# A two-layer graph network on one core: target rows gathered and written plainly in the first stage, projection and last stage as one forward pass

## The chip, the cores and the metric

The kernel runs on one core of one Trainium2 chip. The metric is the device time of one execution in microseconds (us), as the median of three runs. A core has five engines that run side by side: TensorE (PE, with its weight loads as PEld), VectorE (DVE), ScalarE (ACT), GpSimd (POOL) and SyncE (SP). They are ordered among each other by semaphores alone; inside an engine, instructions run in program order. Transfers between the core's memory and HBM are done by DMA engines, on orders that SP, ScalarE or GpSimd issue.

## What is computed

There are 50000 nodes with 256 numbers each and 25000 edges from `src` to `dst`, sorted by `dst`. Both layers normalise the rows, apply a ReLU, compute a message per edge from its source row, sum the messages of the edges that share a target, and add the sums to the target rows. Only targets that have edges change; all other rows of the output are copies of `x`.

```python
h = jnp.maximum(_layernorm(x, axis=-1), 0.0)
x = x + _L0_gnn_ref(h, edge_attr_4, edge_attr_10, ..., src, dst)   # tensor products x radial factor, segment_sum over dst
h = jnp.maximum(_layernorm(x, axis=-1), 0.0)
x = x + _L1_gnn_ref(h, L1_gnn_W, L1_gnn_a, src, dst)               # 8 heads of attention over the edges of a target
...
# first layer: s0, s1, a0, a1 are the scalar and vector parts of source row and edge
out0 = alpha * (einsum('ei,io->eo', s0 * a0, w_00_0) + inv_sqrt3 * einsum('eim,em,io->eo', s1, a1, w_11_0))
out1 = alpha * (einsum('ei,io,em->eom', s0, w_01_1, a1) + einsum('eim,io->eom', s1 * a0[:, :, None], w_10_1))
messages = concatenate([out0, out1.reshape(-1, 192)], axis=1) * radial(edge_len_emb)      # radial: 10 -> 64 silu -> 1
agg = segment_sum(messages, edge_dst, num_segments=50000) / 4
# second layer
Wh = einsum('nf,hfd->hnd', h, W)
e = leaky_relu(s1[:, src] + s2[:, dst], 0.2)          # s1, s2: Wh times the two halves of a
ex = exp(e - segment_max(e, dst)[:, dst])
out = segment_sum(ex / segment_sum(ex, dst)[:, dst] * Wh[:, src], dst)
```

## The kernel before, in words

The edges are padded to 196 tiles of 128 edges; four tiles (G = 4) form a group, and there are 49 groups (NG). A tile has one edge per partition and the 256 features along the free axis. Since the edges are sorted, the edges of one target form a run; a run may go on over a tile's border, so that each tile passes a carry to the next.

The program is five blocks, one after the other, each with its own loops on all engines: `order_edges` (sorts if needed, and here only looks), `prepare` (weights, index columns, and the radial factor of each edge in 49 small rounds), `layer0`, `project`, `layer1`. I call the first two the head, and the others first stage, projection and last stage.

In all three stages GpSimd fetches 128 rows with one indirect DMA per tile (`gather_tile`, L555), VectorE computes means and variances (`statistics`, L563 to L574), ScalarE subtracts the mean and applies the ReLU (`relu_by_act`, L589) or VectorE does, and 1/sqrt(variance) comes from an Ln and an Exp on ScalarE (L602, L605) and three small steps on VectorE (`inverse_std`, L612 to L616).

*First stage* (`layer0`). The output tensor `nodes` is first filled with `x` by SP: 125 copies of 400 KB (`copy_nodes`, L122). Per group VectorE multiplies source rows with edge numbers (L702 to L709) and builds two 0/1 matrices `sel` by comparison (an edge belongs to the run that ends at this row; an edge takes the carry of the tile before). TensorE sums the products over runs (L726), multiplies the sums with the weights (L736, L738) and adds the carry by a product of `sel` with the message of the tile before (L745). ScalarE copies the sums (L765) and the message (L776) out of PSUM. GpSimd adds the message to `nodes` by an indirect DMA whose transfer accumulates in HBM (L657; `compute_op=ALU.add`); rows that don't end a run go to a spare row. GpSimd's order is: gather of group g+3, scatter of group g-3, in turns, four of each, and before them a wait for the message and for the copies of `nodes` that cover these targets.

*Projection* (`project`). Source rows of the new `nodes` are gathered, normalised, transposed on TensorE (L876), multiplied with the weights (L884, 264 columns: 256 features and a score for each of 8 heads), scaled and copied by ScalarE (L930), and stored to HBM by SP; the scores are transposed, and a running maximum over each run goes forward over the edges (L850) and is stored as well.

*Last stage* (`layer1`). The groups are taken backward, so that the maximum of a run, which stands at its last edge, can be passed back to all its edges by a second scan (L1046). Target rows are gathered, normalised, transposed (L1115) and multiplied for their scores (L1125); projected rows and maxima are loaded by SP. VectorE forms logits (L1054 to L1063), two 0/1 matrices (L1069), weighted rows (L1077) and quotients (L1084 to L1089); TensorE sums the weighted rows over runs (L1137) and adds the carry (L1148); ScalarE copies turned rows and sums (L1177, L1183) and takes exponentials (L1188). GpSimd adds the result to `nodes` by accumulating scatters (L1012) and gathers target rows of group j+3 in turns with them.

All loops but GpSimd's are hardware loops (`Fori`) over four groups.

## Time and profile before

| | us |
|---|---|
| median of three runs | 1753.43 (1748.14 to 1753.84) |
| the profiled execution | 1749.86 |
| its span | 1748.1 |
| POOL busy | 1324.2 (76%) |
| PE busy | 1441.5 (82%) |
| DVE busy | 1078.5 (62%) |
| ACT busy | 731.8 (42%) |
| mean granted TensorE clock | 0.77 of full speed |

The rows used are those of one profiled execution: a page with sums over the span, and answers of its trace. An engine's busy share counts its work; time in which an engine stands is put down to what released it. "Issue" is time in which the engine waited for nothing that the profile shows. TensorE's busy time depends on the granted clock, which has two levels, 1.2 and 2.4 GHz; a value of 0.89 is a mean over a stretch. The stages lie at 0 to 96 us (head), 96 to 778 (first stage), 778 to 1053 (projection) and 1053 to 1748 (last stage), split at the first gather of each.

### The profile page before, as it was taken

The page shows a single profiled execution, that of the slowest core. Times are in us where ns is not written, and L with a number is a line of the kernel's source. Part 1 is how long each engine was busy: PE and PEld are TensorE (multiplying, and loading weights), DVE is VectorE, ACT ScalarE, POOL GpSimd, SP SyncE. Part 2 cuts the span into 40 slices and gives each one's busy share as a digit, 9 for nine tenths or more (in the row PEclk, how much of TensorE's full clock was granted, in tenths as well). Part 3 has the DMA queues.
Part 4 walks back from the last instruction along what each step waited for, and adds up shares of the span by engine and source line. Part 5 has one row for each costly group of instructions (what it writes and reads, how often), then busy time and mean ns, then how long its engine had stood idle before and what let it go on. Part 6 is the DMA issues. An engine that isn't in the chain of part 4 may idle for free. (4 is left out here: it accounts for less than half of the span.)

```text
span 1748.1 us, 28648 instructions
## 1 busy us (share of the span) xinstructions
PE 1441.5 (82%) x7270; PEld 1233.8 (71%) x7270; DVE 1078.5 (62%) x3349; ACT 731.8 (42%) x2014; POOL 1324.2 (76%) x1044
## 2 busy tenths in 40 slices
PE   1928797778788888747999995999999967999994
PEld 1828687677777777635777774878888756887882
DVE  4347475556555565517999984675566665666662
ACT  1625354434434343324666662443334333333331
POOL 1656888888888888867777746688888888888887
PEclk9999889998888898878999995665555576555556
DMA  7989964444444444555777764465555565555655
GB/s 183 320 285 342 338 132 75 76 80 78 75 78 78 78 78 75 76 62 161 213 214 221 221 186 152 106 128 119 117 115 116 116 126 116 116 117 115 125 92 60
DMA packets 148708, 243.10 MB, mean 139 GB/s; under 512 B 21616, under 2 KB 125939, under 8 KB 146608
## 3 DMA queue, kind: packets, MB, share of 16 engines
q0 software_dynamic: 84672, 128.51, 40.7%
q1 hardware_dynamic: 63988, 114.06, 20.3%
q8 instruction: 16, 0.26, 0.1%
q14 instruction: 32, 0.26, 0.1%
HBM read 161.51 MB, written 133.78 MB: 169 GB/s over the span
## 5 line engine op out<-in xcount | busy, mean ns | idle before, releaser
L563 DVE BATCH_NORM_STATS2 layer_parts<-layer_rows 128x6 f32<-128x256 f32 x392 | 137.6, 413 | 433.1 <-DMA layer_rows<-x,index 238.1
L657 POOL DMA_INDIRECT nodes<-layer_msg,index x196 | 331.3, 1690 | 59.7 <-issue 51.8
L1012 POOL DMA_INDIRECT nodes<-layer_result,index x196 | 316.4, 1615 | 59.7 <-issue 59.1
L726 PEld LDWEIGHTS psum<-layer_sel,layer_prod 128*128 128x128 f32 x1568 | 234.1, 218 | 109.2 <-issue 61.4
L726 PE MATMUL psum<-layer_sel,layer_prod 128*128 128x128 f32 x1568 | 242.4, 305 | 82.4 <-DVE layer_prod L709 82.4
L555 POOL DMA_INDIRECT layer_rows<-nodes,index x196 | 239.3, 1221 | 72.9 <-issue 58.9
L555 POOL DMA_INDIRECT layer_rows<-x,index x196 | 212.5, 1084 | 77.6 <-issue 56.6
L555 POOL DMA_INDIRECT project_rows<-nodes,index x196 | 186.1, 949 | 68.7 <-issue 56.2
L1125 PEld LDWEIGHTS psum<-w_dst_sb,layer_turned 128*128 128x128 f32 x784 | 200.5, 314 | 38.8 <-issue 3.6
L1137 PE MATMUL psum<-layer_weighted,layer_sel 128*128 128x264 f32 x392 | 225.9, 676 | 0.2
L884 PE MATMUL psum<-w_c_sb,project_turned 128*128 128x264 f32 x784 | 211.9, 393 | 6.8 <-ACT project_turned L917 5.6
L589 ACT ACTIVATE layer_rows<-layer_rows,layer_minus_mean 128x256 f32<-128x256 f32 x392 | 166.5, 497 | 115.6 <-DVE layer_var_eps L574 115.6
L1148 PE MATMUL psum<-layer_total,layer_sel 128*128 128x264 f32 x392 | 198.6, 607 | 0.2
L745 PE MATMUL psum<-layer_msg,layer_sel 128*128 128x256 f32 x392 | 142.0, 447 | 45.0 <-ACT layer_msg L776 45.0
L765 ACT ACTIVATE layer_summed<-psum 128x512 f32<-128x512 f32 x196 | 117.1, 597 | 145.9 <-PE psum L726 145.7
L1177 ACT ACTIVATE layer_turned<-psum 128x256 f32<-128x256 f32 x196 | 75.3, 384 | 245.7 <-PE psum L1115 245.5
L738 PE MATMUL psum<-w_b_sb,layer_summed 128*128 128x64 f32 x1176 | 177.4, 291 | 0.0
L776 ACT ACTIVATE layer_msg<-psum 128x256 f32<-128x256 f32 x196 | 75.0, 383 | 220.7 <-PE psum L745 114.5
L1115 PE MATMUL psum<-ident,layer_rows 128*128 128x128 f32 x392 | 121.3, 412 | 50.8 <-ACT layer_rows L589 49.3
L738 PEld LDWEIGHTS psum<-w_b_sb,layer_summed 128*128 128x128 f32 x1176 | 161.6, 208 | 0.0
L1125 PE MATMUL psum<-w_dst_sb,layer_turned 128*128 128x8 f32 x784 | 159.1, 314 | 2.9 <-ACT layer_turned L1177 2.7
L884 PEld LDWEIGHTS psum<-w_c_sb,project_turned 128*128 128x128 f32 x784 | 134.3, 191 | 25.4 <-ACT project_turned L917 10.6
(135 smaller groups left out, 2285.8 us busy)
## 6 DMA issues: line engine op xcount, KB each, us to landing
nodes<-x SPq DMA_DIRECT2D x125, 400.0 KB, 6.9
wh_rows<-project_wh SPq DMA_DIRECT2D x49, 528.0 KB, 4.0
layer_wh<-wh_rows SPq DMA_DIRECT2D x49, 528.0 KB, 4.1
layer_rows<-x,index POOLq DMA_INDIRECT x196, 2.8
nodes<-layer_msg,index POOLq DMA_INDIRECT x196
project_rows<-nodes,index POOLq DMA_INDIRECT x196
layer_rows<-nodes,index POOLq DMA_INDIRECT x196, 3.2
nodes<-layer_result,index POOLq DMA_INDIRECT x196, 3.8
```

Of the source, the lines that this page charges most:

```text
L555: pool.indirect_dma_start(ln.rows[:, slot, u], None, table, bass.IndirectOffsetOnAxis(ap=index[:, t:t + 1], axis=0)).then_inc(ln.rows_in[s ...
L563: last = dve.bn_stats(ln.parts[:, slot, u], ln.rows[:, slot, u])
L589: last = act.activation(ln.rows[:, slot, u], ln.rows[:, slot, u], ACT.Relu, bias=ln.minus_mean[:, slot, u:u + 1])
L657: pool.indirect_dma_start(io.nodes, bass.IndirectOffsetOnAxis(ap=sh.index[LAST_ROW][:, t:t + 1], axis=0), msg[:, slot, u], None, bounds_ch ...
L726: last = pe.matmul(acc[u % 2][:, c * P:(c + 1) * P], prod[:, q, u, c * P:(c + 1) * P], sel[:, q, 0, u], start=(c == 0), stop=True, skip_gr ...
L738: pe.matmul(vec[:, m], part(1 + m), sh.w_b[:], start=False, stop=False, skip_group_check=True)
L745: pe.matmul(out, sel[:, slot % 2, 1, u], before, start=False, stop=True, skip_group_check=True).then_inc(msg_done, 1)
L884: last = pe.matmul(ps[:, 2 + u % 2, 0:FW], turned[:, u % 2, c * P:(c + 1) * P], sh.w_c[:, c], start=(c == 0), stop=(c == 1))
L1012: pool.indirect_dma_start(io.nodes, bass.IndirectOffsetOnAxis(ap=sh.index[FIRST_ROW][:, t:t + 1], axis=0), result[:, slot, u], None, bound ...
L1125: pe.matmul(scores[slot % 2][:, u, 0:HEADS], turned[:, v % 2, c * P:(c + 1) * P], sh.w_dst[:, c], start=(c == 0), stop=(c == 1))
L1137: pe.matmul(ps[:, 4 + v % 2, 0:FW], sel[:, slot % 2, 0, u], weighted[:, slot % 2, u], start=True, stop=False)
L1148: pe.matmul(ps[:, 4 + v % 2, 0:FW], sel[:, slot % 2, 1, u], before, start=False, stop=True).then_inc(total_done, 1)
```

## The change

**First stage.** Besides the source rows of a group, GpSimd gathers the target rows from `x` (`own_rows`, two groups later). VectorE adds the message to them (`targets`), so that the sum is the new row; GpSimd writes it plainly to a second HBM tensor `x1`, with an index that lies out of bounds for all rows that don't end a run. The new rows are kept: VectorE takes their statistics, ScalarE normalises them with one activation that has a scale and a bias (`target_relu`), TensorE transposes them (`turn_target`) and computes the target scores (`score_targets`), which `layer1` did before. Target rows, the 0/1 matrix of run ends and the scores are stored to HBM, by DMAs that ScalarE issues, and loaded again in the last stage. SP copies `x` twice, into `x1` and into `nodes`. There is one comparison per group where there were two: the carry enters as a product over 32 rows with a loaded row of marks.

**Radial factors.** They are computed in 25 products of 512 columns with one activation each.

**Projection and last stage.** They are one loop over the groups, forward: source rows are gathered from `x1`, normalised, turned, projected, and stay in SBUF. A first scan (`maxima`) runs forward over the scores, a second one backward inside the group, with the group's end closed by a value prepared ahead (`after`). Since the maximum of a run that goes on over a group is then a running one, the carry of the sums is multiplied by an exponential before it enters the next group (`rescale`). The maxima are transposed on TensorE, copied by ScalarE (`maxima_out`), and used in the logits. The result is added to the loaded target rows by VectorE and written plainly to `nodes`.

**Loops.** All loops are written out; there is one block instead of three.

The core of the diff:

```diff
+            def copy_round(table, first_round, r):
+                for slot in range(COPY_SLOTS):
+                    wait_past(sp, sh.copied[slot], 16 * (first_round + r))
...
+                    sp.dma_start(table[some].rearrange("(a b) c -> a (b c)", b=COPY_RUN),
+                                 io.x[some].rearrange("(a b) c -> a (b c)", b=COPY_RUN)).then_inc(sh.copied[slot], 16)
...
+            bound = pool.to_reg(NODES - 1)
+
+            def gather(into, table, index, g, u, landed):
                 t = g * G + u
-                pool.indirect_dma_start(io.nodes, bass.IndirectOffsetOnAxis(ap=sh.index[LAST_ROW][:, t:t + 1], axis=0),
-                                        msg[:, slot, u], None, bounds_check=out_bound,
-                                        compute_op=ALU.add).then_inc(scattered[slot], 16)
...
+            def scatter(table, g, u, landed):
+                t = g * G + u
+                pool.indirect_dma_start(table, bass.IndirectOffsetOnAxis(ap=sh.end_rows[:, t:t + 1], axis=0),
+                                        target[:, g % D, u], None, bounds_check=bound, oob_is_err=False).then_inc(landed[g % D], 16)
...
-                    if g + 3 < NG:
-                        gather_tile(pool, ln, io.x, sh.index[SRC], g + 3, near, u)
-                    if g >= 3:
-                        scatter(g - 3, back, u)
+                    if there(g + 3):
+                        gather(rows, io.x, sh.src_cols, g + 3, u, rows_in)
+                    if there(g - 3):
+                        scatter(io.x1, g - 3, u, z_scattered)
+                    if there(g - 1):
+                        gather(target, io.x, sh.own_rows, g - 1, u, own_in)
...
+                dve.wait_ge(msg_out, (g + 1) * G)
+                dve.wait_ge(own_in[slot], 16 * G * (g // D + 1))
+                dve.tensor_tensor(target[:, slot], target[:, slot], msg[:, g % 2], ALU.add).then_inc(z_done, 1)
+                dve.wait_ge(z_done, g + 1)
+                statistics(dve, normz, g, target[:, slot], zbias_ready, g - 1)
...
+            for g in range(NG + 5):
+                if there(g - 5):
+                    scores_out(g - 5)
+                if there(g - 2):
+                    targets(g - 2)
+                if g and there(g + 1):
+                    source_stats(g + 1, norm0, 0)
+                if there(g):
+                    products(g)
+                if there(g - 2):
+                    target_bias(g - 2)
...
+            for j in range(NG + 2):
+                if there(j):
+                    maxima(j)
+                if there(j + 2):
+                    source_stats(j + 2, norm1, 1)
+                if there(j):
+                    logits(j)
+                if there(j - 2):
+                    quotients(j - 2)
+                if there(j):
+                    weigh(j)
+                if there(j + 2):
+                    wait_past(dve, wh_out, (j - 1) * G)
+                    inverse_std(dve, norm1, j + 2)
+                if there(j) and j:
+                    rescale(j)
...
+            def turn_target(g, u):
+                pe.wait_ge(zrelu_done, g * G + u + 1)
...
+                for c in range(2):
+                    last = pe.transpose(ps[:, 2 + u % 2, tile_cols(c)], zh[:, u % 2, tile_cols(c)], sh.ident[:])
+                last.then_inc(zturn_done, 1)
...
+            for g in range(NG + 3):
+                for u in range(G):
+                    if there(g):
+                        if u < G - 1:
+                            sum_runs(g, u + 1)
+                        elif there(g + 1):
+                            sum_runs(g + 1, 0)
+                        messages(g, u)
+                    if u == 2 and g + 2 < CHUNKS:
+                        factors(g + 2)
+                    if there(g - 2):
+                        turn_target(g - 2, u)
+                    if u == 0 and there(g - 3):
+                        score_targets(g - 3)
...
+            def target_relu(g, u):
+                if u == 0:
+                    act.wait_ge(zbias_ready, g + 1)
+                wait_past(act, zturn_done, g * G + u - 1)
+                act.activation(zh[:, u % 2], target[:, g % D, u], ACT.Relu, bias=zbias[:, g % 2, u:u + 1],
+                               scale=normz.rstd[:, g % 2, u:u + 1]).then_inc(zrelu_done, 1)
...
+                        totals_out(j - 1, u)
+                    if turns:
+                        projected(j + 1, u)
+                    if sums and u == G - 1:
+                        totals_out(j - 1, u)
+                    if there(j + 2):
+                        relu_tile(act, norm1, j + 2, rows[:, (j + 2) % D], u)
+                    if u == 1 and there(j + 2):
+                        guess_inverse_std(act, norm1, j + 2)
+                    if u == 1 and there(j):
+                        maxima_out(j)
+                    if u == 3 and there(j):
+                        exponentials(j)
```

**What stands where now.** The next rows are the engines' programs. First TensorE in the first stage, before, one tile (`layer_summed`: the sums copied out of PSUM; `layer_msg`: the messages):

```order
L726 MATMUL psum<-layer_sel,layer_prod 128x128 x4
L735 REGISTER_ALU
L736 MATMUL psum<-w_a_sb,layer_summed 128x64
L738 MATMUL psum<-w_b_sb,layer_summed 128x64 x3
L745 MATMUL psum<-layer_msg,layer_sel 128x256
L726 MATMUL psum<-layer_sel,layer_prod 128x128 x4
```

After, at the same place, one tile and the beginning of the next (`zh`: the normalised target rows, `zturned`: the same transposed, `from_prev`: the marks of the carry):

```order
L936 MATMUL psum<-msg,from_prev 128x256
L944 MATMUL psum<-ident,zh 128x128 x2
L951 MATMUL psum<-zturned,w_dst_sb 40x512 x2
L914 MATMUL psum<-sel,prod 128x128 x4
L928 MATMUL psum<-w_a_sb,summed 128x64
L930 MATMUL psum<-w_b_sb,summed 128x64 x3
L936 MATMUL psum<-msg,from_prev 128x256
```

Behind the carry (L745 before, L936 now) the sums of the next tile followed at once; now two transposes of a target tile (L944) stand between, and once per group the target scores (L951).

ScalarE in the first stage, before, one tile with the statistics of a group behind it:

```order
L765 ACTIVATE layer_summed<-psum 128x512
L71 ISA
L775 REGISTER_ALU
L776 ACTIVATE layer_msg<-psum 128x256
L587 REGISTER_ALU
L589 ACTIVATE layer_rows<-layer_rows,layer_minus_mean 128x256 x4
L71 REGISTER_ALU
L602 ACTIVATE layer_log_var<-layer_var_eps 128x4
L71 REGISTER_ALU
L605 ACTIVATE layer_guess<-layer_log_var 128x4
L763 REGISTER_ALU
L765 ACTIVATE layer_summed<-psum 128x512
```

After, one tile with two of the DMA issues that stand in its queue:

```order
L1110 ACTIVATE summed<-psum 128x512
L1116 ACTIVATE msg<-psum 128x256
L1122 ACTIVATE zh<-target,zbias,normz_rstd 128x256
L359 ACTIVATE rows<-rows,norm_minus_mean 128x256
L1129 ACTIVATE zturned<-psum 128x2x128
L1134 DMA target_rows<-target 128x4x256
L1150 DMA not_end<-mask_rows 8x512
L1110 ACTIVATE summed<-psum 128x512
L1116 ACTIVATE msg<-psum 128x256
L1122 ACTIVATE zh<-target,zbias,normz_rstd 128x256
```

Between the copy of the message and the next copy of sums there are now per tile the target's activation (L1122), one tile of the source rows (L359; before, four of them in a row once per group) and the copy of the turned target (L1129), and DMA issues.

VectorE in the last stage, before, from the statistics of a group to the weighting:

```order
L563 BN_STATS layer_parts<-layer_rows 128x6 x4
L565 REGISTER_ALU
L566 MEMSET layer_spare 128x1
L568 BN_AGGR layer_mean_var<-layer_parts 128x2 x4
L573 TENSOR_SCALAR layer_minus_mean<-layer_mean_var 128x4
L574 TENSOR_SCALAR layer_var_eps<-layer_mean_var 128x4
L1039 ISA
L1044 REGISTER_ALU
L1046 SCALAR_TENSOR_TENSOR layer_run_top<-layer_mask,layer_run_top,layer_top 8x512
L1077 TENSOR_TENSOR layer_weighted<-layer_wh,layer_weighted 128x4x256
```

After, from the rescaled carry to the logits:

```order
L820 TENSOR_TENSOR carry<-psum,weighted 128x264
L786 SCALAR_TENSOR_TENSOR scan_data<-scan_mask,scan_data,psum 8x512
L793 SCALAR_TENSOR_TENSOR run_max<-scan_mask,after,scan_data 40x512
L341 BN_STATS norm_parts<-rows 128x6 x4
L344 MEMSET norm_spare 128x1
L346 BN_AGGR norm_mean_var<-norm_parts 128x2 x4
L351 TENSOR_SCALAR norm_minus_mean<-norm_mean_var 128x4
L352 TENSOR_SCALAR norm_var_eps<-norm_mean_var 128x4
L801 TENSOR_TENSOR logit<-wh,tops 128x32
L802 TENSOR_TENSOR logit<-tops 128x40
L804 SCALAR_TENSOR_TENSOR leaky<-logit 128x72
L807 TENSOR_TENSOR below<-leaky 128x8
```

Where one scan stood behind the statistics, two scans (L786, L793) now stand ahead of them and the carry's rescaling (L820) ahead of the scans; the logits (L801 to L807), which used maxima from PSUM, stand behind the statistics and read `tops`, which ScalarE writes.

## Rows read from the trace of the kernel before

**Rows 1.** Windows by stage: stretch, us, busy PE, PEld, DVE, ACT, POOL, clock, DMA, GB/s.

```profile
96.00:778.00 682.00, 520.30 (x3528) 483.67 (x3528) 385.59 (x1078) 274.23 (x687) 543.83 (x392) 0.89 0.60 127
778.00:1053.00 275.00, 247.83 (x1372) 195.81 (x1372) 232.23 (x882) 169.24 (x492) 186.29 (x197) 0.95 0.65 196
1053.00:1748.00 695.00, 619.40 (x2156) 507.34 (x2156) 420.15 (x1274) 251.63 (x736) 555.81 (x393) 0.55 0.58 115
```

**Rows 2.** Chain that ended last, share of the span by line.

```profile
POOL nodes L1012 17%; POOL layer_rows L555 11%; DMA layer_rows<-nodes,index 1%; PE psum L1125 0%; PE psum L1115 0%; PE psum L1137 0%; DMA nodes<-layer_result,index 0%; DVE layer_parts L563 0%; PE psum L1148 0%; ACT layer_rows L589 0%; DVE layer_result L1089 0%; PE psum L1127 0%; DVE layer_run_top L1046 0%; DVE layer_weighted L1077 0%; DVE layer_mean_var L568 0%
```

**Rows 3.** POOL's lines: busy us, mean ns | idle before, releaser.

```profile
L657 POOL DMA_INDIRECT nodes<-layer_msg,index x196 | 331.3, 1690 | 59.7 <-issue 51.8 <-DVE layer_prod L709 7.3 <-DMA nodes<-x 0.6
L1012 POOL DMA_INDIRECT nodes<-layer_result,index x196 | 316.4, 1615 | 59.7 <-issue 59.1 <-DVE layer_result L1089 0.3 <-DMA nodes<-layer_result,index 0.3
L555 POOL DMA_INDIRECT layer_rows<-nodes,index x196 | 239.3, 1221 | 72.9 <-issue 58.9 <-DVE layer_result L1089 12.0 <-PE psum L1115 2.0
L555 POOL DMA_INDIRECT layer_rows<-x,index x196 | 212.5, 1084 | 77.6 <-issue 56.6 <-DVE layer_prod L709 12.0 <-DMA nodes<-x 7.8
L555 POOL DMA_INDIRECT project_rows<-nodes,index x196 | 186.1, 949 | 68.7 <-issue 56.2 <-POOLq L623 7.4 <-PE psum L876 5.2
```

**Rows 4.** Timeline of POOL, first stage: start, us, line.

```profile
505.62 2.37 POOL L657 DMA_INDIRECT nodes<-layer_msg,index  x1 [0.30 <-issue]
...
509.58 1.59 POOL L657 DMA_INDIRECT nodes<-layer_msg,index  x1 [0.30 <-issue]
```

**Rows 5.** Timeline of PE and ACT, first stage.

```profile
502.26 0.65 PE L745 MATMUL psum<-layer_msg,layer_sel 128*128 128x256 f32 x2
...
503.01 0.39 ACT L776 ACTIVATE layer_msg<-psum 128x256 f32<-128x256 f32 x1 [0.79 <-PE psum L745]
...
503.29 1.69 ACT L589 ACTIVATE layer_rows<-layer_rows,layer_minus_mean 128x256 f32<-128x256 f32 x4
...
510.93 1.05 PE L726 MATMUL psum<-layer_sel,layer_prod 128*128 128x128 f32 x8
...
512.66 0.65 PE L745 MATMUL psum<-layer_msg,layer_sel 128*128 128x256 f32 x2
```

**Rows 6.** Timeline of PE and ACT, projection.

```profile
900.50 0.38 PE L876 MATMUL psum<-ident,project_rows 128*128 128x128 f32 x2
...
900.59 0.48 ACT L930 ACTIVATE project_wh<-psum,project_rstd 128x264 f32<-128x264 f32 x1 [0.38 <-PE psum L884]
...
900.72 1.06 PE L884 MATMUL psum<-w_c_sb,project_turned 128*128 128x264 f32 x4
```

**Rows 7.** Timeline of DVE and ACT, last stage.

```profile
1300.50 0.19 DVE L1057 TENSOR_TENSOR layer_logit<-layer_wh,layer_dst_score 128x32 f32<-128x32 f32 x1
...
1301.24 0.17 DVE L1084 TENSOR_SCALAR layer_denom<-layer_total 128x32 f32<-128x32 f32 x1
...
1301.84 1.22 DVE L1089 TENSOR_TENSOR layer_result<-layer_total,layer_inv 128x1024 f32<-128x1024 f32 x1
...
1308.89 1.41 DVE L563 BATCH_NORM_STATS2 layer_parts<-layer_rows 128x6 f32<-128x256 f32 x4 [4.63 <-DMA layer_rows<-nodes,index]
...
1310.83 0.16 DVE L574 TENSOR_SCALAR layer_var_eps<-layer_mean_var 128x4 f32<-128x4 f32 x1
...
1310.96 1.27 DVE L1046 TENSOR_TENSOR_SCAN layer_run_top<-layer_mask,layer_run_top,layer_top 8x512 f32<-8x512 f32 x1
...
1311.03 1.71 ACT L589 ACTIVATE layer_rows<-layer_rows,layer_minus_mean 128x256 f32<-128x256 f32 x4 [1.64 <-DVE layer_var_eps L574]
...
1312.16 1.19 DVE L1077 TENSOR_TENSOR layer_weighted<-layer_wh,layer_weighted 128x1024 f32<-128x1024 f32 x1
```

**Rows 8.** DMA, us 60 to 300 (queue and issue), then the whole span.

```profile
q1 hardware_dynamic: 3900, 44.55, 51.3%
...
layer_rows<-x,index POOLq DMA_INDIRECT x69, 7.3
...
layer_rows<-x,index POOLq DMA_INDIRECT x196, 2.8
```

1721 lines of the change are left out of this document (885 added, 836 removed).

## The prediction

> **What bounds the kernel now.** I read the stages first, then the chain that ended last, then the engine that the chain names, then the short timelines of the engines that would have to keep up. [rows 1] splits the span at the first gather of each stage: a head of 96 us, the first stage (682 us), the projection (275 us), the last stage (695 us). GpSimd (POOL) is busy for 544 of 682 us and for 556 of 695 us in the two long stages, with nearly the same 392 and 393 instructions. [rows 2] names the same thing: the scatter of the last stage (L1012) and the gather (L555) head the lines of the chain. [rows 3] gives the price: a gather 1.08 us in the first stage, 0.95 us in the projection and 1.22 us in the last stage, an accumulating scatter 1.69 and 1.62 us, and about 0.30 us of issue before each (59.7 us over 196). Four tiles of gather and scatter are 4 x (1.08 + 1.69 + 0.60) = 13.5 us in the first stage and 4 x (1.22 + 1.62 + 0.60) = 13.8 us in the last; 49 groups of each make 661 and 674 us of the 682 and 695. The long stages go at GpSimd's pace. In the projection 196 gathers of 1.25 us are 245 of 275 us; TensorE is as busy there (248 us).
>
> **The head.** It shrinks. The radial factors were 49 rounds through four engines; now they are 25 products of 512 columns on TensorE and one activation each, beside the first gathers. Two products of 264 columns take 1.06 us [rows 6], so one of 512 takes about 1.03 us and 25 take 26 us at the higher clock, 52 at the lower; loading and the marks before that I put at 15 us as now, the first statistics and products at 10. I take 50 us (bounds 40 and 70).
>
> **First stage, GpSimd.** Per tile a second gather (the target's row) is added and the accumulating scatter becomes a plain write, which skips rows that do not end a run. No row of before shows a plain write. It has one read and one write per row like a gather, and like the old scatter it checks a bound; so it lies between 0.95 and 1.69 us [rows 3]. Cheaper than a gather is not excluded (skipped rows), but the gather is the nearest row in kind and I take 1.08. A group is then 4 x (1.08 + 1.08 + 1.08 + 0.90) = 16.6 us; with the write at 1.69 it is 19.0 us. A GpSimd transfer that runs beside VectorE's two-input products is drawn out [rows 4] (2.37 us against 1.59); VectorE gets one such addition more and one comparison less per group, so the mean of this stage is kept.
>
> **First stage, TensorE and ScalarE.** This is the new part that I think binds as much. TensorE's order is now: sum four chunks of a tile, four products and the carry of the tile before it, and then two transposes of the normalised target two groups back. Those transposes wait for a ScalarE activation that stands in ScalarE's queue behind the copy of the message that TensorE has just finished. From [rows 5]: the carry ends at 502.26 + 0.65 = 502.91, the copy starts at 503.01, the next activation at 503.29, and one activation over 256 columns needs about 0.5 us until its result is there: TensorE stands for 0.10 + 0.28 + 0.50 + 0.05 = 0.93 us per tile. Then two transposes, 0.38 us [rows 6], then sums and messages of the next tile, 510.93 to 512.66 + 0.65 = 2.38 us [rows 5]. That is 3.69 us per tile, 14.8 us per group, plus once per group the target scores, two products of 512 columns, 2.06 us: 16.9 us at 2.4 GHz, of which 13.1 us are TensorE's own work. ScalarE fills the pause and the rest: its copies, two activations per tile and five DMA issues fit in what TensorE leaves. Queued behind the new wait are the sums of the next tile, and behind those VectorE's message wait and GpSimd's write.
>
> The granted clock decides how much more. In the first stage it was 0.89 in the mean [rows 1], that is 2.4 GHz with about 22% of the time at 1.2. The new stage has more work per group and shorter pauses, so I take half of that share, 11%. At 1.2 GHz TensorE's 13.1 us take up to twice as long, a group 29.9 us. 89% of the time at 16.9 and 11% at 29.9 give 17.8 us per group; since GpSimd's 16.6 lies close below and the two will not always mesh, 18.0. Bounds: 16.6 (both hidden) and 19.0 (22% at the lower clock, or the write at 1.69).
>
> **First stage, sum.** Two groups without target work at about 12 us, 47 at 18.0 = 846 us, and 11 us from the last message to its write having landed: 881 us after the head.
>
> **DMA.** The rows of x are now copied twice, and targets and selections are stored to be loaded again. In the stretch in which the copy ran the hardware queue moved 44.55 MB in 51.3% of 240 us, 2.76 us per MB [rows 8]. A second copy of 51.2 MB is 141 us, the stores of 25.7 and 12.8 MB are 106 us. The first stage used 0.60 of 682 us = 409 us [rows 1]; a gather costs at most (0.65 x 275 - 71 for the old 25.9 MB store) / 196 = 0.55 us, 108 us for 196. Together 764 us of some 880: hidden, but only just, and not evenly, since the copies fill the first half. A gather landed after 7.3 us while the copy ran and after 2.8 us in the mean of the stage [rows 8].
>
> The Trainium skill, "DMA: Bandwidth & Descriptors", section "Issuing engines are not separate DMA queues", says that transfers started by different engines share the same 16 DMA engines and interleave, so that a second issuing engine saves issue time alone. By that, moving the stores to ScalarE's queue buys no bandwidth, and the fourth rival below is the result; the landing times of [rows 8] agree with it.
>
> **Projection and last stage become one.** What goes: 196 gathers of the projection (275 us with its fill), the store and reload of its rows, one comparison pair per group. What comes into the last stage's loop: projection products on TensorE, a second scan, a rescaled carry, an addition of the target rows. GpSimd needs 4 x (1.22 + 1.22 + 0.60) = 12.2 us per group, 13.8 if the write stays at 1.62. TensorE has per tile the projection's two transposes, four instructions and one small transpose, 1.25 us as the projection ran, and two sums of 264 columns, 1.06: 9.2 us per group plus the turned maxima, under 10.
>
> VectorE is what I think binds. Its order holds a ring: rescale the carry, two scans, statistics of the group two ahead; ScalarE cannot go on before those statistics, because the activation on them stands ahead of all its other work; only five instructions later it copies the maxima, for which VectorE waits with the logits; then logits, quotients, target addition, weighting, and the next rescale. The steps [rows 7]: 0.4 (264 elements, between 0.19 for 32 and 1.22 for 1024); two scans 2 x 1.27; statistics 1308.89 to 1310.83 + 0.16, 2.1; ScalarE from the activation to the maxima: two activations of 0.43, two copies of 0.4, a scaled copy of 0.48 [rows 6], two small ones and the maxima, together 2.9, in which VectorE has nothing; logits 1.0; quotients 1301.24 to 1301.84 + 1.22, 1.8, and the target addition 1.2; weighting 1.2; three small ones of 0.16 with their hand-overs 0.5. Sum 13.7 us. TensorE's dips to 1.2 GHz fall into a slack of 3 us; I add 0.5 for those that do not: 14.2. Bounds: 12.2 (GpSimd alone) and 15.2 (VectorE at 13.7 with a fifth of the time at TensorE's doubled 20 us). 49 groups are 696 us. Before them a fill of 26 us (four gathers, landing, statistics, the head of each group scored), after them a drain of 20 us.
>
> **The sum.** 50 + 881 + 26 + 696 + 20 = 1673 us of span against 1748.1; the profiled execution took 1749.86, 1.8 us more than its span, and lies 0.2% below the median of 1753.43. So 1675 for an execution like it, 1678 against the median: 4.3% faster. The gain is the projection's 275 us and 46 us of the head; the first stage gives 199 of them back, and fill and last loop the rest.
>
> **Rivals.** (a) The two rings do not show, because the engines run far enough ahead, and GpSimd sets both stages: 50 + 24 + 47 x 16.6 + 11 + 26 + 49 x 12.2 + 20 = 1509, about 1515. For it: GpSimd set both before. Against: both waits stand in program order. (b) The write is no cheaper than the accumulating scatter, the change then does half of what it says: 19.0 us per group, 1678 + 47 = 1725. For it: the bound check is in both. (c) Slower: TensorE is at 1.2 GHz for half of the first stage. 0.5 at 16.9 and 0.5 at 29.9 give 21.6 us per group, 47 x 3.6 = 169 us more, 1847. It decides from 19.6 us per group, that is 32% of the time at the lower level, a mean granted clock of 0.84. For it: the last stage of before ran at 0.55 with TensorE busy for 619 of 695 us [rows 1]. Against: the projection, with as many transposes, ran at 0.95. (d) The copies and stores draw the landing out to twice 7.3 us. A target row is asked for over a loop of 16.6 us and VectorE needs it before some 11.4 us of its own: (16.6 + 14.6 + 11.4) / 2 = 21.3 us per group in the half in which the copies run, 24 x 3.3 = 79 us more, 1757: no change.
>
> **How the numbers follow.** Forecast 0.45 (1600 to 1740), (a) 0.14, (b) 0.13, (c) 0.20, (d) 0.08. A measurement of this kernel can tell about 0.3% from no change. Faster by more: forecast, (a) and nearly all of (b), 0.70. Within it: most of (d), 0.07. Slower: (c) and the rest, 0.23. The range takes in (a) and (d) with their spread and leaves out (c): 1510 to 1785.
>
> **What would show it.** A first stage of 17 to 19 us per group with TensorE waiting for the target's activation once per tile; write instructions of about 1.0 to 1.1 us; last-stage groups of about 14 us with VectorE waiting for ScalarE's copy of the maxima and GpSimd waiting for results; a granted clock of 0.9 or more in both. Wrong it would be if GpSimd has no waits left (a), if the writes are as long as before (b), if the first stage's clock is below 0.84 (c), or if VectorE waits for target rows (d).

## The result and the profile after

The changed kernel takes 2102.18 us in the median (2097.29 to 2134.5) against 1752.29 for the kernel before (the three runs above and a fourth): a ratio of 1.199 with a 95% interval of 1.196 to 1.202. It is 20% slower, where 4.3% faster was forecast.

The execution that was profiled took 2134.5 us, 32 us (1.5%) more than the median; its last stage (938 us) is as long as in the other runs that leave that stage as it is (936 to 946 us), so the excess lies in the first stage.

The stages of the changed kernel, to be read against [rows 1] (stretch, us, busy time of PE, PEld, DVE, ACT, POOL, granted clock, DMA share, GB/s). They are split at the first gather of a target row, at the first group that begins behind the copies, and at the first gather from `x1`:

```profile
0.00:54.80 54.80, 19.60 (x62) 10.81 (x64) 25.61 (x84) 17.57 (x35) 19.18 (x31) 1.00 0.95 251
54.80:398.90 344.10, 252.63 (x1199) 196.74 (x1194) 147.05 (x483) 123.92 (x317) 158.58 (x156) 0.71 0.97 349
398.90:1194.50 795.60, 651.04 (x3102) 473.01 (x3102) 423.79 (x1388) 345.29 (x874) 439.25 (x417) 0.75 0.31 103
1194.50:2132.80 938.30, 818.94 (x2419) 492.08 (x2417) 506.75 (x1384) 353.63 (x989) 422.49 (x393) 0.67 0.31 98
```

TensorE's clock is 0.71 and 0.75 in the first stage (0.89 before) and 0.67 in the last, where 0.55 in the last stage and 0.95 in the projection stood before. The copies fill the DMA engines until about 385 us. The chain that ended last, by engine and by line, which named GpSimd before [rows 2], names TensorE:

```profile
PE 67%; DMA 9%; DVE 9%; ACT 8%; issue 4%; POOL 1%; ACTq 1%; SPq 0%; DVEq 0%; POOLq 0%
PE psum L1010 15%; PE psum L914 9%; PE psum L1052 8%; PE psum L1038 8%; PE psum L930 6%; PE psum L936 5%; DMA x_rows<-x 4%; DMA target_scores<-score 4%; PE psum L944 4%; PE psum L951 4%; ACT zh L1122 3%; DVE weighted L815 3%; PE psum L1002 3%; ACT msg L1116 2%; PE psum L928 2%
```

GpSimd has waits left. Its lines, to be read against [rows 3] (busy us, mean ns of one | idle before and its releaser):

```profile
L590 POOL DMA_INDIRECT nodes<-target,end_rows x196 | 211.9, 1081 | 100.2 <-issue 58.4 <-DVE target L836 41.7
L585 POOL DMA_INDIRECT target<-x,own_rows x196 | 210.8, 1075 | 59.7 <-issue 59.1 <-DMA x_rows<-x 0.3 <-DVE target L739 0.3
L585 POOL DMA_INDIRECT rows<-x_rows,src_cols_sb x196 | 209.7, 1070 | 411.9 <-DVE target L836 213.2 <-PE psum L1002 117.2 <-issue 81.4
L590 POOL DMA_INDIRECT x_rows<-target,end_rows x196 | 207.3, 1058 | 110.9 <-issue 99.1 <-ACT zh L1122 11.5 <-DVE prod L733 0.3
L585 POOL DMA_INDIRECT rows<-x,src_cols_sb x196 | 197.0, 1005 | 403.9 <-issue 226.5 <-DMA nodes<-x 101.4 <-ACT zh L1122 40.4
```

The plain writes (L590) take 1.06 and 1.08 us, the accumulating ones took 1.69 and 1.62: the change does what it says. But 412 and 404 us of idle time stand before the gathers.

**What a group takes.** A group of the first stage from one addition of the messages (L739) to the next, once at 2.4 GHz and once almost wholly at 1.2:

```profile
419.76:437.90 18.14, 14.17 (x92) 10.69 (x92) 11.87 (x40) 9.55 (x25) 10.36 (x11) 1.00 0.34 111
573.65:600.65 27.00, 24.06 (x94) 17.85 (x94) 11.88 (x39) 9.66 (x25) 12.75 (x13) 0.56 0.26 85
```

And four groups of the last stage in a row, from one weighting (L815) to the next; this pattern (20.7, 20.7, 15.9, 14.3, at times with a third 20.7) repeats to the end:

```profile
1549.79:1564.11 14.32, 12.49 (x49) 7.88 (x49) 10.29 (x29) 7.01 (x21) 8.49 (x9) 0.88 0.42 131
1564.11:1584.78 20.67, 18.86 (x49) 11.23 (x49) 10.26 (x28) 7.14 (x21) 11.67 (x12) 0.59 0.32 101
1584.78:1605.46 20.68, 18.86 (x49) 11.29 (x49) 10.28 (x29) 7.26 (x21) 8.49 (x9) 0.59 0.28 91
1605.46:1621.35 15.89, 14.07 (x49) 8.66 (x49) 10.28 (x29) 7.20 (x21) 5.48 (x6) 0.79 0.34 106
```

At the higher clock the groups are what the prediction said, 18.1 against 18.0 and 14.3 against 14.2. At the lower clock TensorE's own work, 18.9 us, and a pause of 1.8 us fill the 20.7 us of a group.

**Where the clock falls.** TensorE around the end of such a fast group (start, us, line; in brackets the idle time before):

```profile
1545.43 1.16 PE L1010 MATMUL psum<-w_c_sb,turned 128*128 128x264 f32 x4
...
1548.98 0.27 PE L1018 MATMUL psum<-ident,wh 128*8 128x128 f32 x1
...
1551.07 0.71 PE L1038 MATMUL psum<-weighted,sel 128*128 128x264 f32 x2 [1.82 <-DVE weighted L815]
...
1552.85 2.13 PE L1010 MATMUL psum<-w_c_sb,turned 128*128 128x264 f32 x4
```

Until 1549.2 us four products of 264 columns take 1.16 us. Then TensorE stands for 1.82 us, as VectorE has not weighted the rows (L815) yet. The next such products take 2.13 us: the clock has fallen to 1.2 GHz right behind the pause. It fell behind the pause in each of the four groups above and stayed down for between 3.4 and 17.1 us. One of the two long stretches, in which TensorE never stands:

```profile
1565.90:1583.00 17.10, 17.10 (x43) 10.24 (x41) 8.54 (x24) 5.50 (x16) 8.93 (x9) 0.50 0.29 96
```

**The ring in the first stage.** VectorE's and ScalarE's waits in the stretch with the copies (us in total, times, longest):

```profile
DVE score L753 <- DMA target_scores<-score: 105.0, 8, 26.2
...
ACT rows L359 <- DVE norm_var_eps L352: 97.5, 11, 23.3
```

And in the rest of the first stage:

```profile
DVE score L753 <- DMA target_scores<-score: 179.2, 37, 6.7
...
ACT rows L359 <- DVE norm_var_eps L352: 127.6, 34, 4.8
```

One turn of it, in order of time:

```profile
517.36 0.27 ACTq L1142 DMA_DIRECT2D target_scores<-score  x1
...
519.38 0.68 DVE L753 TENSOR_TENSOR score<-psum,not_end 8x512 f32<-8x512 f32 x1 [6.45 <-DMA target_scores<-score]
...
520.10 1.22 DVE L739 TENSOR_TENSOR target<-target,msg 128x1024 f32<-128x1024 f32 x1
...
521.36 1.40 DVE L341 BATCH_NORM_STATS2 normz_parts<-target 128x6 f32<-128x256 f32 x4
...
523.36 1.40 DVE L341 BATCH_NORM_STATS2 norm_parts<-rows 128x6 f32<-128x256 f32 x4
...
525.29 0.16 DVE L352 TENSOR_SCALAR norm_var_eps<-norm_mean_var 128x4 f32<-128x4 f32 x1
...
525.48 0.51 ACT L359 ACTIVATE rows<-rows,norm_minus_mean 128x256 f32<-128x256 f32 x1 [2.75 <-DVE norm_var_eps L352]
```

ScalarE issues the store of the target scores as the last thing of its group (L1142). VectorE's group begins with the next scores (L753), which need a buffer, and there are two: it waits until that store has landed, 6.45 us here and up to 26.2 us beside the copies. Here only 2.0 of the 6.45 us lie behind the store's issue (517.36 to 519.38); for the rest VectorE stands because ScalarE has not come to the end of its group. Only behind it come the target's addition and statistics (L739, L341) and then the statistics of the source rows (L341, L352), for which ScalarE waits in turn (L359). What stands behind that in ScalarE's queue is what TensorE waits for. The kernel before has no such store, and [rows 4 to 8] no such wait.

### The profile page after: what moved, and what is told of

Its sections match the earlier page's. It is cut to its first block, busy times and chain, and to the rows that moved or that the text cites. A ratio compares the mean times of both kernels' runs of the same rounds, so it can differ in the third digit from the quotient of the medians.

```text
span 2132.8 us, 24569 instructions
## 1 busy us (share of the span) xinstructions
PE 1742.2 (82%) x6775; PEld 1172.7 (55%) x6775; DVE 1103.2 (52%) x3337; ACT 840.4 (39%) x2214; POOL 1039.5 (49%) x995
## 3 DMA queue, kind: packets, MB, share of 16 engines
q0 software_dynamic: 47088, 113.03, 16.6%
## 4 chain that ended last, share of the span: by engine, by line
PE 67%; DMA 9%; DVE 9%; ACT 8%; issue 4%; POOL 1%; ACTq 1%; SPq 0%; DVEq 0%; POOLq 0%
PE psum L1010 15%; PE psum L914 9%; PE psum L1052 8%; PE psum L1038 8%; PE psum L930 6%; PE psum L936 5%; DMA x_rows<-x 4%; DMA target_scores<-score 4%; PE psum L944 4%; PE psum L951 4%; ACT zh L1122 3%; DVE weighted L815 3%; PE psum L1002 3%; ACT msg L1116 2%; PE psum L928 2%
## 5 line engine op out<-in xcount | busy, mean ns | idle before, releaser
L585 POOL DMA_INDIRECT rows<-x_rows,src_cols_sb x196 | 209.7, 1070 | 411.9 <-DVE target L836 213.2
L1010 PE MATMUL psum<-w_c_sb,turned 128*128 128x264 f32 x784 | 347.0, 587 | 8.3 <-ACT turned L1208 8.3
L914 PEld LDWEIGHTS psum<-sel,prod 128*128 128x128 f32 x1568 | 264.1, 254 | 64.7 <-issue 62.8
L359 ACT ACTIVATE rows<-rows,norm_minus_mean 128x256 f32<-128x256 f32 x392 | 194.8, 500 | 261.6 <-DVE norm_var_eps L352 260.8
L944 PE MATMUL psum<-ident,zh 128*128 128x128 f32 x392 | 104.8, 357 | 234.7 <-ACT zh L1122 234.7
L914 PE MATMUL psum<-sel,prod 128*128 128x128 f32 x1568 | 289.1, 344 | 2.6 <-DVE prod L733 1.8
L1010 PEld LDWEIGHTS psum<-w_c_sb,turned 128*128 128x128 f32 x784 | 205.7, 283 | 130.6 <-ACT turned L1208 88.4
L590 POOL DMA_INDIRECT x_rows<-target,end_rows x196 | 207.3, 1058 | 110.9 <-issue 99.1
L590 POOL DMA_INDIRECT nodes<-target,end_rows x196 | 211.9, 1081 | 100.2 <-issue 58.4
L585 POOL DMA_INDIRECT target<-x,own_rows x196 | 210.8, 1075 | 59.7 <-issue 59.1
L944 PEld LDWEIGHTS psum<-ident,zh 128*128 128x128 f32 x392 | 48.4, 171 | 323.4 <-ACT zh L1122 319.5
L930 PE MATMUL psum<-w_b_sb,summed 128*128 128x64 f32 x1176 | 213.9, 333 | 0.0
L930 PEld LDWEIGHTS psum<-w_b_sb,summed 128*128 128x128 f32 x1176 | 197.9, 248 | 0.0
L753 DVE TENSOR_TENSOR score<-psum,not_end 8x512 f32<-8x512 f32 x49 | 33.5, 683 | 294.2 <-DMA target_scores<-score 292.3
L936 PE MATMUL psum<-msg,from_prev 32*128 32x256 f32 x390 | 167.8, 516 | 0.0
```

Source lines behind the costliest of these rows:

```text
L359: act.activation(rows[:, u], rows[:, u], ACT.Relu, bias=ln.minus_mean[:, g % ln.depth, u:u + 1]).then_inc(ln.relu_done, 1)
L585: pool.indirect_dma_start(into[:, g % D, u], None, table, bass.IndirectOffsetOnAxis(ap=index[:, t:t + 1], axis=0)).then_inc(landed[g % D], 16)
L590: pool.indirect_dma_start(table, bass.IndirectOffsetOnAxis(ap=sh.end_rows[:, t:t + 1], axis=0), target[:, g % D, u], None, bounds_check=bo ...
L914: last = pe.matmul(ps[:, u % 2, tile_cols(c)], prod[:, g % 2, u, tile_cols(c)], sel[:, g % R3, u], start=(c == 0), stop=True, skip_group_c ...
L930: last = pe.matmul(vec[:, m], summed[:, u % 2, tile_cols(1 + m)], sh.w_b[:], start=False, stop=(k == 0), skip_group_check=True)
L936: last = pe.matmul(out, sh.from_prev[TOP:P, g % R3, tile_cols(u)], before, start=False, stop=True, skip_group_check=True)
```

## The experiments

Three theories stood against each other: the order (the ring above), the clock (TensorE at 1.2 GHz sets the time, whatever the order), and the copies (the DMA engines are full). All edits are made in the changed kernel; times are medians of four to five runs.

**e1: four buffers for the scores.**

```diff
-        score_stored = sems("score_stored", 2)
+        score_stored = sems("score_stored", 4)
...
-                wait_past(dve, score_stored[g % 2], 16 * (g // 2))
+                wait_past(dve, score_stored[g % 4], 16 * (g // 4))
```

> Edit: four buffers for the target scores instead of two, nothing else. Order theory: in the first stage VectorE's loop begins with the score and waits there until the store of the score two groups back has landed (279 us in the profile of the changed kernel), and the source statistics for which ScalarE waits (225 us) stand behind it; with four buffers VectorE waits only for the last message of the group, some 2 us earlier, and in the stretch with the copies up to 10 us earlier. That is 36 x 2 + 8 x 9 = about 140 us less: 1960 us (1920 to 2010). Clock theory: the first stage is long because TensorE is at 1.2 GHz; then the wait only moves to another place and the time stays within 2080 to 2110.

1961.24 us, 141 less, as the order theory said. But the clock went up with it, 0.75 to 0.91 behind the copies (the rest of the first stage, then one group):

```profile
410.00:1031.20 621.20, 494.37 (x2848) 359.92 (x2846) 388.69 (x1276) 318.83 (x802) 419.59 (x386) 0.91 0.37 121
711.12:728.24 17.12, 13.22 (x84) 9.72 (x84) 11.90 (x40) 9.59 (x25) 13.40 (x13) 1.00 0.43 137
```

So it doesn't tell yet how much is the wait and how much the clock. A group at 2.4 GHz is only 1.0 us shorter than in the changed kernel (17.12 against 18.14).

**e2: the source statistics first.**

```diff
+                if g and there(g + 1):
+                    source_stats(g + 1, norm0, 0)
                 if there(g - 5):
                     scores_out(g - 5)
                 if there(g - 2):
                     targets(g - 2)
-                if g and there(g + 1):
-                    source_stats(g + 1, norm0, 0)
```

> Edit: VectorE takes the statistics of the source rows ahead of the score and the targets in each group of the first stage. Order theory: ScalarE's wait for these statistics (128 us after the copies, 98 us beside them) goes, since they no longer stand behind the landing of the score's store; about 36 x 3 + 40 = 150 us less, 1950 us (1910 to 2000). VectorE's wait for the store stays, as it has time there. Clock theory: within 2080 to 2110.

1996.92 us, 105 less where about 150 was expected: the direction is right, the size smaller.

**e5: both edits of e1 and e2.**

> Edit: four score buffers and the source statistics first, together; last stage as in the changed kernel. Order theory: the two edits open the same ring at two places, so the gains (141 and 105 us) do not add: 1930 us (1890 to 1965), with groups of 17.1 us at 2.4 GHz as in either, and the waits of VectorE for the store and of ScalarE for the statistics both gone. If they were two separate losses: 1855 us.

1951.07 us, 151 less than the changed kernel where the two alone gave 141 and 105. The gains do not add, as expected of one ring that is opened at two places; but all three come to groups of 17.1 us at 2.4 GHz, and a floor that they share (see e6) would do the same.

**e9: the order as it is, the pauses of the first stage filled.** The products write a part of PSUM that nobody reads.

```diff
+            def fill(bank, times):
+                for _ in range(times):
+                    pe.matmul(ps[:, bank, 272:512], sh.ident[:], sh.w_c[:, 0].rearrange("p h d -> p (h d)")[:, 0:240],
+                              start=True, stop=True, skip_group_check=True)
...
                     if there(g - 2):
+                        if there(g):
+                            wait_past(pe, zturn_out, (g - 2) * G + u - 1)
+                            fill(2 + u % 2, 1)
                         turn_target(g - 2, u)
                     if u == 0 and there(g - 3):
                         score_targets(g - 3)
+                        if there(g):
+                            fill(3, 4)
```

> Edit: the changed kernel with its order and its buffers as they are, but TensorE does extra products of 240 columns in its pauses of the first stage: one ahead of each turned target tile, four behind the target scores, into a part of PSUM that nobody reads. Clock theory: in the changed kernel a group of the first stage takes 18.1 us at 2.4 GHz and 26.8 us at 1.2; the pauses cost little by themselves and much by the clock that falls after them. With the pauses filled the 36 groups after the copies take about 18.3 us in place of 21.8: 125 us less, 1975 us (1940 to 2020), granted clock there over 0.9. Order theory: the wait for the store and the statistics is lost time at either clock; the extra products change nothing or cost up to 49 x 2 = 100 us: 2090 to 2200.

2019.16 us, 83 less, by useless work alone. The stretch behind the copies and one of its groups:

```profile
410.00:1093.00 683.00, 627.11 (x3640) 453.41 (x3638) 417.77 (x1359) 343.93 (x869) 466.73 (x414) 0.99 0.37 120
707.97:727.20 19.23, 17.74 (x103) 12.67 (x102) 11.99 (x40) 9.97 (x26) 13.75 (x13) 1.00 0.39 128
```

The same stretch took 784.5 us from 410 us on in the changed kernel and takes 683.0 now, at 0.99 of the clock: 36 groups of 21.8 us in the mean became 36 of 19.0. The two waits are still there in it:

```profile
ACT rows L359 <- DVE norm_var_eps L352: 154.3, 33, 5.1
...
DVE score L753 <- DMA target_scores<-score: 145.0, 37, 4.4
```

So behind the copies most of the loss is the clock, not the waits themselves. Beside the copies nothing is gained, although the clock is 0.81 there (0.71 in the changed kernel): 11 groups take 28.3 us each, and took 28.0. With four buffers (e1) they take 22.6 us, so the wait for the store is 5.4 us of each. No run puts these products at another place of the first stage, as e12 does in the last; filled pauses and mere extra work are not told apart here.

**e4: the pause of the last stage filled.**

```diff
+                if sums and turns:
+                    wait_past(pe, total_out, (j - 1) * G - 1)
+                    for _ in range(3):
+                        pe.matmul(ps[:, 4, 272:512], sh.ident[:], sh.w_c[:, 0].rearrange("p h d -> p (h d)")[:, 0:240],
+                                  start=True, stop=True, skip_group_check=True)
                 for u in range(G):
                     if sums:
                         sum_weighted(j - 1, u)
```

> Edit: in the last stage TensorE does three extra products of 240 columns per group, into a part of PSUM that nobody reads, in the pause in which it waits for the weighted rows (1.85 us per group). Clock theory: the groups that take 20.7 us are those at 1.2 GHz, in which TensorE is busy nearly throughout, and the pause is what the clock falls after; with the pause filled the clock stays at 2.4 GHz and all groups take about 14.4 us: 49 x 3.75 = 185 us less, 1915 us (1890 to 1950), granted clock of the last stage over 0.95. Rival, the order in VectorE and ScalarE sets the last stage whatever the clock: the time stays or grows by 49 x 1.5 = 75 us, 2100 to 2180.

1862.88 us, 239 less, more than expected. The last stage and one of its groups:

```profile
1191.50:1876.00 684.50, 610.64 (x2702) 398.19 (x2700) 502.80 (x1384) 332.67 (x989) 466.00 (x393) 0.96 0.43 135
1503.41:1516.40 12.99, 12.14 (x57) 8.05 (x56) 10.19 (x30) 6.69 (x20) 9.73 (x8) 1.00 0.46 145
```

What is left of the pause in that group:

```profile
1504.68 0.71 PE L1038 MATMUL psum<-weighted,sel 128*128 128x264 f32 x2 [0.80 <-DVE weighted L815]
```

938 us became 684.5. The pause is shorter, not gone: 0.80 us, with which the clock stayed at 1.00 from 1229 us to 1844 us. Nearly all groups take 13.0 us, since at a steady 2.4 GHz the ring of VectorE and ScalarE is shorter than in the 14.3 us of a group that still had a part at 1.2.

**e12: the same products at another place.**

```diff
                     if u == 1 and there(j):
+                        if sums and turns:
+                            wait_past(pe, tops_out, j)
+                            for _ in range(3):
+                                pe.matmul(ps[:, 7, 272:512], sh.ident[:], sh.w_c[:, 0].rearrange("p h d -> p (h d)")[:, 0:240],
+                                          start=True, stop=True, skip_group_check=True)
                         turn_maxima(j)
```

> Edit: the three extra products of e4_filled_pause stand at another place of TensorE's order, ahead of the turned maxima, for which VectorE waits (L801); they lie on the ring there, so that the pause of 1.85 us before the weighted rows stays. It tells a filled pause from mere extra work. Pause theory: the clock falls as in the changed kernel (0.65 to 0.7 in the last stage), the slow groups grow by up to 3.2 us and the fast ones by 1.6: 49 x 2.5 = 120 us more, 2220 us (2130 to 2270). Rival, more work on TensorE keeps the clock up wherever it stands: groups of 13.0 + 1.6 = 14.6 us, 1930 us (1900 to 1960).

2047.61 us: neither. The last stage, and the two parts of one of its groups:

```profile
1179.30:2044.60 865.30, 746.18 (x2701) 474.72 (x2699) 506.12 (x1384) 357.31 (x989) 437.00 (x393) 0.80 0.34 106
1504.15:1514.35 10.20, 8.45 (x41) 5.54 (x39) 5.04 (x12) 5.23 (x15) 3.53 (x4) 1.00 0.19 59
1514.35:1521.20 6.85, 6.78 (x16) 4.27 (x16) 5.23 (x18) 2.04 (x5) 5.52 (x5) 0.50 0.57 188
```

TensorE around the border of the two:

```profile
1512.33 0.27 PE L1018 MATMUL psum<-ident,wh 128*8 128x128 f32 x1
1514.42 1.25 PE L1038 MATMUL psum<-weighted,sel 128*128 128x264 f32 x2 [1.82 <-DVE weighted L815]
```

The pause is still there, 1.82 us, and the clock falls behind it, in every group of 17.1 us from the seventh on: it is the pause that brings the clock down, and extra work elsewhere doesn't prevent it. Against the expectation, the clock came back after 6.85 us in every one of these groups, where it had stayed down for up to 17.1 us in the changed kernel; in this the rival is right in part. Why it came back sooner is not settled.

**e3: the second copy paced.**

```diff
             for r in range(COPY_ROUNDS):
+                sp.wait_ge(prod_ready, 5 + r * 7 // 4)
                 copy_round(io.nodes, COPY_ROUNDS, r)
```

> Edit: the 25 rounds of the second copy of x go out one per 1.75 groups instead of all at once. Copy theory: 12 groups take 29.6 us each while the copies fill the DMA engines (95%) and the later ones 21.8 us; the second copy covers some 7 of the 12, so that 7 x 8 = 56 us go: 2045 us (2020 to 2070). If a spread copy costs the later groups what it spares the first ones: 2090 to 2110. Order and clock theories say nothing of it beyond that.

2119.36 us, 17 more, so nothing is gained: VectorE's wait for the store is 280 us in all, 292 in the changed kernel. That spreading the copy merely spreads the loss while the store stands on VectorE's path fits this, and e10 below.

**e6: the target turned one tile later**, on top of e5 (ScalarE's copy of the turned tile moves along).

```diff
+                    if u and there(g - 2):
+                        turn_target(g - 2, u - 1)
+                    if u == 0 and there(g - 3):
+                        turn_target(g - 3, G - 1)
+                    if there(g):
+                        messages(g, u)
...
-                    if there(g - 2):
-                        turn_target(g - 2, u)
```

> Edit: as e5_order_both, and TensorE turns a target tile one tile later, behind the sums of the next, so that it does not stand for ScalarE's activation (0.96 us per tile). Pause theory: TensorE's ring falls from 17.1 to about 13.5 us, GpSimd's 4 x (1.0 + 1.06 + 1.08 + 0.9) = 16.2 us then sets the groups, and the clock falls less often: first stage 49 x 16.5 = 810 us, in all 55 + 10 + 810 + 938 = about 1815 us (1780 to 1860). If the 17.1 us are set by something else than this pause: as e5_order_both.

1906.49 us, 45 less than e5, and far from 1815. Behind the copies most groups take 17.2 us, as e5's did at 2.4 GHz, but now at a clock of 0.84: TensorE no longer sets them. GpSimd does. Its lines from 410 to 901 us (busy us, mean ns of one | idle before and its releaser):

```profile
L585 POOL DMA_INDIRECT target<-x,own_rows x116 | 136.1, 1174 | 35.3 <-issue 35.3
L585 POOL DMA_INDIRECT rows<-x,src_cols_sb x110 | 131.5, 1195 | 33.5 <-issue 33.2 <-DVE prod L733 0.3
L590 POOL DMA_INDIRECT x_rows<-target,end_rows x116 | 120.2, 1036 | 35.3 <-issue 28.0 <-DVE prod L733 7.0 <-ACT zh L1125 0.3
```

Transfers (388 us) and idle times (104 us), none of which is longer than the 0.30 us of an issue, fill the 491 us. The expectation had taken the means of the whole span of the changed kernel, 1.00, 1.06 and 1.08 us; here the gathers take 1.17 and 1.20, since those beside VectorE's products take between 1.6 and 2.0 us and the others about 1.0. In e5 a group at 2.4 GHz already leaves GpSimd next to nothing:

```profile
635.60:652.70 17.10, 13.20 (x86) 9.70 (x85) 12.01 (x39) 9.60 (x24) 13.42 (x13) 1.00 0.42 136
```

Its 13.4 us of transfers and twelve issues of 0.30 us are 17.0 of the 17.1 us. TensorE's ring and GpSimd's pace met there, so that taking the pause out of the ring could not make these groups shorter.

**e7: e5 with the filled pause of e4. e8: e6 with it.**

> Edit: e5_order_both with the filled pause of e4_filled_pause in the last stage. The two stages are apart in time, so the gains add: e5 less 239 us, about 1695 us (1650 to 1730), under the kernel before. If the clock of one stage hung on the other: more than 1750.

1704.1 us, ratio 0.972 (0.966 to 0.977): 398 less than the changed kernel, and 151 + 239 = 390. The two stages' losses add.

> Edit: e6_turn_late with the filled pause in the last stage. 55 + 10 + 810 + 690 = about 1565 us (1540 to 1620): GpSimd sets the first stage, the ring of VectorE and ScalarE (13.0 us) the last, both at 2.4 GHz. If the first stage's clock still falls: 1620 to 1700.

1653.44 us, ratio 0.942 (0.938 to 0.945), 88 more than expected. The miss lies in the first stage, 913 us for 820, and there beside the copies: 15 groups up to 397 us take 21.5 us each, the 33 behind them 16.9 in the mean, where 16.5 was reckoned for all. The clock behind the copies is 0.84 as in e6; it does not set these groups, GpSimd does.

**e10: e8 with the copy paced as in e3. e11: e8 without the second copy.**

> Edit: e8_late_and_fill with the second copy paced, one round per 1.75 groups. In e8 the 14.5 groups beside the copies take 24.6 us each and the later ones 17.2 us, with GpSimd's own work as the bound. Copy theory: with the store of the scores off the path, spreading helps now: the second copy's share of the stretch, about half, 7 x 6 = 40 us, goes: 1610 us (1585 to 1635). If the copies cost the same wherever they run, as in e3_paced_copy: 1640 to 1675.

> Edit: e8_late_and_fill without the second copy; the rows of the output that no edge points to are left out of the computation. It prices the second copy: if it is hidden beside 880 us of work, as the prediction put it, the time stays at 1640 to 1660; if every group beside it pays 7 us, 1600 (1580 to 1620).

1620.58 and 1612.11 us. Without the wait for the store the second copy costs 41 us beside the first groups, and 8 us when it is paced, which is about the spread of the runs (1615 to 1626 us in e10, 1608 to 1617 in e11). e10 is the best version: ratio 0.923 (0.920 to 0.926) to the kernel before. Its two stages:

```profile
54.10:922.50 868.40, 786.42 (x4294) 597.75 (x4289) 570.72 (x1870) 446.21 (x1186) 633.93 (x572) 0.83 0.67 233
922.50:1613.60 691.10, 616.01 (x2707) 400.70 (x2705) 502.56 (x1385) 334.31 (x993) 465.80 (x393) 0.95 0.43 134
```

## Why the prediction was wrong

The sum gave a span of 1673 us; the profiled execution had 2132.8, 460 more. By the stages above: 5 in the head (54.8 against 50), 259 in the first stage (1139.7 against 881, with the 32 us by which this execution lies above the median), 196 in the last (938.3 against 26 + 696 + 20).

**What held.** The head. The plain write, taken at 1.08 us, measured 1.06. TensorE's and ScalarE's ring of the first stage, taken at 16.9 us, measured 17.1 in e1 and e5; its terms came out as well (in e5 13.2 us of TensorE's work and 0.96 us of waiting per tile, taken at 13.1 and 0.93), but GpSimd is as full there, so the 17.1 us alone do not show which of the two set the group. GpSimd's own 16.6 us measured 17.2 (e6). VectorE's ring of the last stage, taken at 13.7, measured 13.0 (e4). The prices at 1.2 GHz, 29.9 and 20 us, measured 27 and 20.7. GpSimd's transfers of the last stage, taken at 1.22, are 1.07 and 1.08 us, which nothing hung on. The upper bound of 15.2 us for the last stage should be 14.6 to 15.0 by its own terms; the groups of 20.7 us lie beyond either.

**The step that failed: the clock.** "I take half of that share, 11%" in the first stage, and "I add 0.5" in the last. Measured were 0.75 behind the copies, which is half of the time at 1.2 GHz, and 0.67 in the last stage, two thirds; there 18.9 us of TensorE's work at 1.2 GHz do not fit into the slack that the prediction saw. The argument was that more work and shorter pauses keep the clock up. What counts here is that a pause comes back in every group: 1.82 us in the last stage, and the waits of the ring in the first. Rival (c) had the clock, and with 21.6 us per group nearly the 21.8 us measured behind the copies, but in the first stage alone (1847 us); the last stage, where [rows 1] shows 0.55 for the kernel before, was set against the projection's 0.95 and let go. In the kernel before, that low clock cost little, because GpSimd set the stage (674 of 695 us). The change took work from GpSimd in this stage, and the clock became the bound. Filling the pauses gave back 239 us in the last stage (e4) and 83 in the first (e9).

The Trainium skill, "TensorE: Matmul & The Clock Gate", section "A second HAM failure mode: psum-queue depth-cycling", tells of a kernel in which TensorE idles briefly between groups of products often enough that the clock swings between its two levels, and of the throughput that this loses. The trace agrees, with 1.82 us of idle time per group of 14.3 to 20.7 us; here the pause comes from a wait for VectorE.

**The second step that failed: a wait that was not in the working.** The first stage's sum had VectorE beside the ring. Its order begins with a wait for a buffer that a store must free, ScalarE issues this store last in its group, and the statistics that ScalarE needs stand behind the wait. That is 1.0 us per group at 2.4 GHz (18.1 against 17.1 in e1) and pulls the clock down behind the copies (0.75 against 0.91 in e1); beside the copies it is 5.4 of the 28.0 us per group (11 groups from 90.4 to 398.9 us; 22.6 in e1). Rival (d) had drawn-out landing for the target rows; these took 9.8 us there (the source rows 7.3 before, [rows 8]), but VectorE waited 13 us in all for them, and 105 us for the store.

The stores from ScalarE's queue did not escape the copies. Issues by line, with KB each and median us to landing (where the trace has one), in the stretch with the copies and then, last, over the whole span:

```profile
target_rows<-target ACTq DMA_DIRECT2D x11, 512.0 KB, 18.5
...
target<-x,own_rows POOLq DMA_INDIRECT x55, 9.8
...
target_scores<-score ACTq DMA_DIRECT2D x8, 16.0 KB
...
target_rows<-target ACTq DMA_DIRECT2D x49, 512.0 KB, 3.3
```

This is what the Trainium skill, "DMA: Bandwidth & Descriptors", section "Issuing engines are not separate DMA queues", says of transfers issued by different engines, and the trace agrees: 18.5 us beside the copies, which SP issues, against 3.3 over the whole span for the same store.

**Hidden copies.** "Hidden, but only just" was right on the bytes and wrong on the effect: with the order mended, the second copy costs 41 us (e8 against e11). Landings beside it are longer (in the first 397 us the 256 KB stores took 30.3 us in the median in e8, 6.7 in e11); which of them costs the 41 us is not shown.

## What to carry to other kernels

Price a stage at both of TensorE's levels, and do not take the share of the lower level from another stage, or from the same stage before the change (0.89 became 0.75 here): look for waits of TensorE that come back in every group. A low clock costs little while another engine sets the pace, and becomes the bound once that engine is relieved. A short wait of TensorE that recurs in every group can be dearer than its length, and here a few useless products in it gave back more time than the change was to gain. Where a loop gets a buffer that a store must free, look at what stands behind that wait in the engine's order, and at when the store is issued as well as how long it takes to land beside the busiest transfers. When a wait has been taken out, price the other engines again with the durations of the new stage: GpSimd's transfers were longer in e6 than in the mean of the changed kernel.

## What the runs showed of the hardware that was not expected

- TensorE was busy for 12.5 to 18.9 us of groups of 14.3 to 20.7 us and still ran at 1.2 GHz for two thirds of the stage; three extra products of 240 columns in the one pause of 1.82 us left 0.80 us of it, held the clock at 2.4 GHz (0.96 over the stage) and made the kernel 239 us faster. The same three products elsewhere in the group left the pause, the clock fell behind it in every group from the seventh on, and 55 us were gained.
- An indirect write that skips rows took 1.06 us, a gather of 128 rows 1.00 to 1.08, the accumulating write before 1.69 (means). In e6 the gathers beside VectorE's products took 1.6 to 2.0 us, the others about 1.0. How much of the 0.6 us is the accumulation and how much the skipped rows was not tried.
- A store of 16 KB made VectorE wait up to 26 us beside the copies. In the turn shown above, where they were done, it waited 6.45 us, of which 2.0 us lay between the store's issue and VectorE's start.
